# Graph attention over four head pairs: a loop written out, doubled weight buffer, all-neighbour sums in 60 of 64 steps

## The chip, the cores and the metric

The kernel runs on one core of a Trainium2 chip. The metric is the device time of one execution in microseconds (us), as the median of several runs. Lower is better. Five engines work side by side on the core, each with an instruction stream of its own: TensorE (PE in the profile, its weight loads as PEld), VectorE (DVE), ScalarE (ACT), GpSimd (POOL) and SyncE (SP, which here only issues DMAs). They meet at semaphores.

## The reference, cut to what matters

Four graph layers over 4096 nodes with 64 features run one after another, each followed by a residual sum and a layer norm. The change lies in the second, a graph attention with 8 heads of 8 features. `adj` is a 4096 x 4096 matrix of zeros and ones.

```python
feats = (X @ W).reshape(-1, H, D)                 # 4096 x 8 x 8
a_self  = einsum('nhd,hd->nh', feats, att_self)
a_neigh = einsum('nhd,hd->nh', feats, att_neigh)
scores = leaky_relu(a_self.T[:, :, None] + a_neigh.T[:, None, :], 0.2)
scores = scores + (-1e10 * (1.0 - A))[None, :, :]
attn = softmax(scores, axis=-1)
out = einsum('hij,jhd->ihd', attn, feats) + bias  # then relu
```

The exponential of a leaky sum splits by the sign of `a_self[i] + a_neigh[j]`: on either side it is a product of a factor of i and a factor of j. So the kernel needs, for every head, a 0/1 matrix "neighbour and positive" (the mask), the sum of weighted features under that mask, and the sum of the other side's weighted features over all neighbours, from which the masked part is subtracted.

## The kernel before, in words

**Stages.** The first layer streams `adj` in (until about 200 us of the span) and keeps it in SBUF as one byte per entry, `adj8`, 32 tiles of 128 x 4096. The attention follows, to about 804 us. The last two layers multiply with `adj8` again, in fp32, to the end.

**Attention.** Heads are taken in four pairs. A pair has 64 mask steps: step k belongs to head `k // 32` of the pair and to node tile `k % 32`. Three things happen in a step.

- One engine writes the comparison, 128 x 4096 bytes, into one of five mask buffers (`mask[k % RING]`). `on_dve(k)` says which: 25 of the 64 go to DVE (`compare`, L1097), 39 to ACT as a saturating sigmoid (L614).
- DVE ANDs the comparison with `adj8` in place (`conj`, L1088).
- PE multiplies the mask with the pair's weighted features `g`, split in three bf16 parts: 32 matmuls with 54 columns (L827), then 16 more for the sums over all neighbours (L835). The 32 row tiles of those sums are made in 64 halves, one a step; four halves fill one of two banks, which DVE empties (`evac_sd`, L1076).

A mask buffer comes free (`mask_free`) when PE has ended the 32 mask matmuls of its step; the writer of step k waits for step k - 5 (`buffer_free`). DVE runs all of it in one order written by hand (`steps`): in iteration k the comparison of step k, if it is DVE's, and then the AND of step k - 1.

**Between pairs.** DVE copies the pair's thresholds (`begin`, L1114), makes its first comparison, sums the last head's banks (`finish_head`, `evac_head`, L1067), which it may do when `sd_done` says that the pair's last all-neighbour half is done, copies the next pair's weighted features from `g_next` to `g` (L1120) and so releases PE (`g_loaded`). `finish_tail` and `combine` follow between the next pair's first steps. The next pair's features are made in mid-pair: DVE multiplies (`make_next`), ACT rounds (`cast_next`, L597) into `g_next`.

**Loops.** PE, ACT, DVE and SP each have a hardware loop over the pairs (`Fori`: L815, L619, L1166, L423). Addresses and semaphore targets inside come from registers, and each wait with a register is an instruction of its own. ACT's loop covers three pairs, the fourth is written out. In the fourth pair GpSimd divides the finished heads (`divide`, L375 and L376) after DVE has inverted the sums (L1176).

## Time and profile before

| | |
|---|---|
| median of three runs | 1128.5 us (1127.77 to 1130.58) |
| the profiled execution, its own time | 1128.42 us |
| its span, first to last instruction | 1126.6 us |
| DVE busy in the span | 941.6 us (84%) |
| ACT busy | 910.7 us (81%) |
| PE busy | 841.3 us (75%) |
| POOL busy | 88.5 us (8%) |
| chain that ended last | DVE 30%, PE 25%, ACT 17%, issue 14%, DMA 13% |

The shares are averages over stages with different limits. In the attention the interesting numbers are the busy times of DVE and ACT in one pair, and the idle time just ahead of an ACT instruction with what ended it.

### The profile page before, as it was taken

The numbers are of one execution on the slowest core, as the hardware profiler recorded it, in microseconds if no ns is written. First come the engines' busy times: TensorE is split into PE (matmuls) and PEld (weight loads), VectorE is DVE, ScalarE is ACT, GpSimd is POOL, SyncE is SP. The second block draws the span as 40 slices with busy tenths as digits, with TensorE's granted clock in tenths as the row PEclk, the third lists the DMA queues.
The fourth block names the chain that finished last, engine by engine and source line by source line (L and its number), as shares of the span: only waits on it lengthen the run. The fifth ranks groups of instructions, "written<-read, shape, count | busy, mean of one in ns | idle before, by whom it ended". The sixth has DMA issues, their size and how long they took to land.

```text
span 1126.6 us, 37721 instructions
## 1 busy us (share of the span) xinstructions
PE 841.3 (75%) x16966; PEld 764.3 (68%) x16966; DVE 941.6 (84%) x1048; ACT 910.7 (81%) x516; POOL 88.5 (8%) x270
## 2 busy tenths in 40 slices
PE   4777776566776766675767665767479999999996
PEld 4777775465765766675667665666458888887885
DVE  3555556899999999999999999999947776779898
ACT  3434344799999999999999997999758787887885
POOL 1444442000000000000000004010000000000000
PEclk7988988789798888987888977988779999999998
DMA  9999990500202001011010020010000000000001
GB/s 330 416 416 417 416 414 35 174 3 3 77 3 78 3 3 77 3 35 46 3 77 3 3 79 2 10 38 3 2 1 1 1 1 1 1 1 1 1 6 33
DMA packets 21744, 90.50 MB, mean 80 GB/s; under 512 B 11216, under 2 KB 11472, under 8 KB 12368
## 3 DMA queue, kind: packets, MB, share of 16 engines
q1 hardware_dynamic: 20688, 87.82, 19.7%
q8 instruction: 142, 2.33, 0.9%
q10 hardware_dynamic: 896, 0.20, 0.1%
q14 instruction: 18, 0.15, 0.0%
HBM read 85.79 MB, written 2.23 MB: 78 GB/s over the span
## 4 chain that ended last, share of the span: by engine, by line
DVE 30%; PE 25%; ACT 17%; issue 14%; DMA 13%; SPq 1%; DVEq 0%; ACTq 0%; POOL 0%; POOLq 0%
PE bank L864 17%; DMA big<-in_adj_dram 13%; ACT big L614 10%; DVE big L1088 9%; DVE big L1097 7%; ACT low L614 4%; PE bank L827 3%; DVE ring L1192 2%; DVE adj L938 2%; PE bank L878 2%; DVE low L1067 1%; PE bank L875 1%; DVE low L1088 1%; PE bank L835 1%; ACT ring L637 1%
## 5 line engine op out<-in xcount | busy, mean ns | idle before, releaser
L614 ACT ACTIVATE big<-big,low 128x4096 fp8e4<-128x4096 f32 x108 | 394.6, 3695 | 13.6 <-PE bank L827 11.1
L827 PE MATMUL bank<-low,big 128*128 128x54 bf16 x6656 | 240.9, 196 | 143.1 <-DVE big L1088 132.6
L827 PEld LDWEIGHTS bank<-low,big 128*128 128x128 fp8e4 x6656 | 220.0, 103 | 153.7 <-issue 152.8
L1088 DVE TENSOR_TENSOR big<-big,adj 128x1024 int32<-128x1024 int32 x208 | 255.1, 1251 | 6.7 <-ACT big L614 4.1
L864 PE MATMUL bank<-ring,rhs 128*128 128x512 f32 x1024 | 250.6, 400 | 10.3 <-ACT ring L637 5.4
L637 ACT ACTIVATE ring<-adj 128x2048 fp32r<-128x2048 fp8e4 x116 | 216.4, 1909 | 34.3 <-PE bank L864 34.2
L1097 DVE TENSOR_SCALAR big<-big,low 128x4096 uint8<-128x4096 f32 x100 | 234.7, 2347 | 1.2 <-DVE low L1114 0.7
L864 PEld LDWEIGHTS bank<-ring,rhs 128*128 128x128 f32 x1024 | 191.0, 191 | 54.7 <-ACT ring L637 6.7
L1192 DVE CAST ring<-adj 128x2048 fp32r<-128x2048 fp8e4 x140 | 169.3, 1224 | 42.3 <-PE bank L864 41.4
L614 ACT ACTIVATE low<-big,low 128x4096 fp8e4<-128x4096 f32 x48 | 177.3, 3693 | 0.0
L835 PE MATMUL bank<-low,adj 128*128 128x54 bf16 x4096 | 172.8, 197 | 5.4 <-issue 5.3
L835 PEld LDWEIGHTS bank<-low,adj 128*128 128x128 fp8e4 x4096 | 146.8, 102 | 6.6 <-issue 6.5
L938 DVE TENSOR_SCALAR_CACHE_REDUCE adj<-big 128x2048 uint8<-128x2048 f32 x32 | 73.2, 2286 | 76.9 <-DMA big<-in_adj_dram 76.8
L748 PE MATMUL bank<-low,adj 128*128 128x64 bf16 x3072 | 112.6, 204 | 6.7 <-issue 6.7
L748 PEld LDWEIGHTS bank<-low,adj 128*128 128x128 fp8e4 x3072 | 111.7, 106 | 7.4 <-issue 7.3
L827 PE MATMUL bank<-low 128*128 128x54 bf16 x1536 | 53.3, 193 | 46.1 <-DVE low L1088 44.7
L510 ACT ACTIVATE root<-deg 128x1 f32<-128x1 f32 x32 | 6.5, 203 | 94.0 <-DVE deg L944 94.0
L827 PEld LDWEIGHTS bank<-low 128*128 128x128 fp8e4 x1536 | 48.6, 101 | 49.6 <-issue 49.1
L505 ACT ACTIVATE adj<-big 128x2048 uint8<-128x2048 f32 x32 | 60.7, 1897 | 6.4 <-DMA big<-in_adj_dram 6.4
L1088 DVE TENSOR_TENSOR low<-low,adj 128x1024 int32<-128x1024 int32 x48 | 58.6, 1222 | 1.6
L739 PE MATMUL bank<-low,ident 128*128 128x64 f32 x64 | 14.8, 315 | 32.3 <-POOL low L458 32.3
L468 POOL MEMSET low<- 128x512 f32 x1 | 0.5, 524 | 453.0 <-DVE low L1120 453.0
(140 smaller groups left out, 550.9 us busy)
## 6 DMA issues: line engine op xcount, KB each, us to landing
big<-in_adj_dram SPq DMA_DIRECT2D x64, 1024.0 KB, 13.1
big<-scratch_rows SPq DMA_DIRECT2D x7, 2048.0 KB, 8.3
big<-scratch_rows SPq DMA_DIRECT2D x3, 512.0 KB, 4.2
feat<-in_x_dram SPq DMA_DIRECT2D x2, 512.0 KB, 5.8
scratch_x<-big SPq DMA_DIRECT2D x4, 256.0 KB, 2.8
big<-scratch_x SPq DMA_DIRECT2D x1, 1024.0 KB, 5.2
out_dram<-feat SPq DMA_DIRECT2D x8, 128.0 KB, 2.0
low<-in_L_gnn_weight_dram SPq DMA_DIRECT2D x8, 16.0 KB, 2.5
```

The costliest lines, as they stand in the source:

```text
L505: nc.scalar.activation(adj8[:, j, 0:NH], stage[2 * j % STAGES], ACT.Copy, scale=ONE_FP8, accum_out=deg2[:, 0, j:j + 1])\
L614: nc.scalar.activation(mask[k % RING].bitcast(FP8), s_row[e], ACT.Sigmoid, bias=k_cur[:, k:k + 1], scale=STEP, saturate=False).then_inc(cm ...
L637: nc.scalar.activation(slot(n), slot_source(n), ACT.Copy).then_inc(conv_act, 1)
L748: last = nc.tensor.matmul(bank[it // 8][:, (it % 8) * F:(it % 8 + 1) * F], adj8[:, j, it * P:(it + 1) * P].bitcast(FP8), z_part[:, j % 2, ...
L827: last = nc.tensor.matmul(bank[SUM_BANKS[e][it // PER_BANK]][:, c0:c0 + C3], m8[:, it * P:(it + 1) * P], g[:, jt, e, :, :].rearrange("p q ...
L835: last = nc.tensor.matmul(bank[4 + t // 2 % 2][:, t % 2 * C3:(t % 2 + 1) * C3].rearrange("p (m c) -> p m c", c=D + 1), adj8[:, j, t * P:(t ...
L864: last = nc.tensor.matmul(bank[c][:, :], rhs[:, j, :, :].rearrange("p e f -> p (e f)"), slot(n)[:, a, 512 * b:512 * (b + 1)], start=(j == ...
L878: last = nc.tensor.matmul(bank[c][:, k * P + a * F:k * P + (a + 1) * F], moved[:, m % 2, (2 * k + a) * P:(2 * k + a + 1) * P], fold[:, 0 i ...
L938: v.tensor_scalar(adj8[:, j, NH:2 * NH], stage[h % STAGES], ONE_FP8, 0.0, ALU.mult, ALU.add, accum_out=deg2[:, 1, j:j + 1]).then_inc(stage ...
L1088: v.tensor_tensor(m32, m32, a32, ALU.bitwise_and).then_inc(mask_ready, 1)
L1097: v.tensor_scalar(mask[k % RING].bitcast(U8), s_row[e], n_cur[:, k:k + 1], ONE_FP8, ALU.is_gt, ALU.mult)\
L1192: v.tensor_copy(slot(n), slot_source(n)).then_inc(conv_dve, 1)
```

## The change

The four pairs are written out on every engine in place of the loops, with constants in all waits. The two copies of `g` alternate by pair, so that ACT's rounding of the next pair goes straight into the half that PE will read: the copy L1120 and the semaphore `g_made` are gone, and ACT's third rounding signals `g_loaded` itself. The 64 halves of the all-neighbour sums are put into steps 0 to 59 (`sd_halves`; steps 14, 29, 44 and 59 take two), and `evac_sd` follows four steps after the step that ends a bank. `finish_head` now waits for `mask_free` of the head's last step rather than for `sd_done`. The share of DVE's comparisons is 25, 25, 25 and 24 in the four pairs; the last pair's other 40 are ACT's.

```diff
-DVE_SHARE = 25, 64
+DVE_SHARE = 25, 25, 25, 24
-def on_dve(k):
+def on_dve(pr, k):
-    part, whole = DVE_SHARE
-    return (k + 1) * part // whole > k * part // whole
+    return (k + 1) * DVE_SHARE[pr] // 64 > k * DVE_SHARE[pr] // 64
...
+SD_STEPS = 60
+def sd_halves(k):
+    return range(min(k, SD_STEPS) * 64 // SD_STEPS, min(k + 1, SD_STEPS) * 64 // SD_STEPS)
+def sd_step(m):
+    return next(k for k in range(64) if sd_halves(k).stop >= 4 * m + 4)
...
     def wait(self):
-        self.eng.wait_ge(self.sem, self.loop + self.n)
-        if self.passed is not None:
-            self.eng.sem_inc(self.passed, 1)
+        self.eng.wait_ge(self.sem, self.n)
...
             def cast_next(pr, q):
+                if q == 0:
+                    act.wait_ge(sd_done, HALF * pr)
                 act.wait_ge(g_left, 6 * pr + 4 + q)
-                ins = nc.scalar.activation(g_next[:, :, :, q, :], g_val[:, :, :, :], ACT.Copy)
-                ins.then_inc(g_cast if q < 2 else g_made, 1)
-            def pair_masks(pr, casts):
+                nc.scalar.activation(g[(pr + 1) % 2][:, :, :, q, :], g_val[:, :, :, :], ACT.Copy).then_inc(g_cast if q < 2 else g_loaded, 1)
+            for pr in range(PAIRS):
...
-            with act.Fori(0, PAIRS - 1) as pr:
-                chain.body(pr, 1)
-                pair_masks(pr, True)
-                chain.end(PAIRS - 1)
-            pair_masks(PAIRS - 1, False)
...
-            with pe.Fori(0, PAIRS) as pr:
+            def all_neighbours(pr, half):
+                t, first = half // 2, half % 2 * HALF
+                if half % 4 == 0:
+                    pe.wait_ge(sd_free, HALF * pr + t // 2 + 1)
+                for j in range(first, first + HALF):
...
+                if half % 4 == 3:
+                    last.then_inc(sd_done, 1)
+            for pr in range(PAIRS):
                 pe.wait_ge(g_loaded, pr + 1)
                 for k in range(STEPS):
                     pe.wait_ge(mask_ready, STEPS * pr + k + 1)
-                    pe.sem_inc(pe_passed, 1)
...
                     last.then_inc(mask_free, 1)
-                    if k % 4 == 0:
-                        pe.wait_ge(sd_free, HALF * pr + t // 2 + 1)
-                        pe.sem_inc(pe_passed, 1)
-                    for j in range(k % 2 * HALF, k % 2 * HALF + HALF):
...
+                    for half in sd_halves(k):
+                        all_neighbours(pr, half)
...
             def finish_head(pr, e):
-                dve.wait_ge(sd_done, HALF * pr + HALF // 2 * (e + 1))
+                dve.wait_ge(mask_free, RING + STEPS * pr + T * (e + 1))
                 evac_head(pr, e, 1)
             def begin(pr):
...
-                compare(pr, first)
+                compare(pr, first_of[pr])
                 finish_head(pr - 1, 1)
-                dve.wait_ge(g_made, pr)
-                v.tensor_copy(aux[:, 0:T * C3].bitcast(BF16), aux[:, T * C3:2 * T * C3].bitcast(BF16)).then_inc(g_loaded, 1)
...
-                    if k >= 7 and k % 4 == 3:
-                        evac_sd(pr, (k - 7) // 4)
+                    for m in range(HALF):
+                        if k == sd_step(m) + 4:
+                            evac_sd(pr, m)
...
-            with dve.Fori(0, PAIRS - 1) as pr:
-                chain.body(pr, 2 * 3 + 5)
+            for pr in range(PAIRS - 1):
                 steps(pr, 12, STEPS + 1, also=lambda k: make_next(pr, k))
                 begin(pr + 1)
-                steps(pr + 1, 0, 2)
-                evac_sd(pr, HALF - 1)
-                steps(pr + 1, 2, 4)
+                steps(pr + 1, 0, 4)
                 finish_tail(pr)
                 steps(pr + 1, 4, 12, also=lambda k: combine_last(pr, k))
...
             finish_head(PAIRS - 1, 1)
-            evac_sd(PAIRS - 1, HALF - 1)
             finish_tail(PAIRS - 1)
```

Three places show what moves. First PE, before, at the end of the loop's body (L827 are mask matmuls, L835 all-neighbour matmuls, REGISTER_ALU and ISA set and test registers):

```order
L827 MATMUL bank<-low,big 128x54 [waits mask_ready]
L827 MATMUL bank<-low,big 128x54 x31
L835 MATMUL bank<-low,adj 128x54 x16
L815 REGISTER_ALU
L815 COMPARE_AND_BRANCH
```

The same place in the change, steps 62 and 63 of a pair and the first step of the next (there L835 are the mask matmuls and L818 the all-neighbour ones):

```order
L835 MATMUL bank<-low,big 128x54 [waits mask_ready]
L835 MATMUL bank<-low,big 128x54 x31
L835 MATMUL bank<-low,big 128x54 [waits mask_ready]
L835 MATMUL bank<-low,big 128x54 x31
L835 MATMUL bank<-low,big 128x54 [waits mask_ready,g_loaded]
L835 MATMUL bank<-low,big 128x54 x17
L835 MATMUL bank<-low,big 128x54 [waits acc_free]
L835 MATMUL bank<-low,big 128x54 x13
L818 MATMUL bank<-low,adj 128x54 [waits sd_free]
```

The branch is gone, and the last four steps of a pair have no all-neighbour matmuls.

Second DVE between two pairs, before (L1088 AND, L1097 comparison, L1067 the head's sums, L1120 the copy of the features, L1076 an all-neighbour bank):

```order
L1088 TENSOR_TENSOR big<-big,adj 128x1024 [waits cmp_dve]
L1114 ISA [waits cmp_dve]
L1114 COPY low<-low 128x64
L1115 REGISTER_ALU
L1095 ISA [waits cols_ready]
L1096 ISA [waits row0_loaded]
L1097 TENSOR_SCALAR big<-big,low 128x4096 [waits mask_free]
L1067 TENSOR_REDUCE low<-bank 128x162 [waits sd_done]
L1067 TENSOR_REDUCE low<-bank 128x90
L1120 COPY low<-low 128x3456 [waits g_made]
L1085 ISA
L1088 TENSOR_TENSOR big<-big,adj 128x1024 [waits cmp_act]
```

and now (L1086 AND, L1095 comparison, L1065 the head's sums, L1074 an all-neighbour bank):

```order
L1074 TENSOR_REDUCE low<-bank 128x36 [waits sd_done]
L1086 TENSOR_TENSOR big<-big,adj 128x1024 [waits cmp_dve]
L1112 COPY low<-low 128x64 [waits cmp_dve]
L1095 TENSOR_SCALAR big<-big,low 128x4096 [waits mask_free,row0_loaded,cols_ready]
L1065 TENSOR_REDUCE low<-bank 128x162 [waits mask_free]
L1065 TENSOR_REDUCE low<-bank 128x90
L1086 TENSOR_TENSOR big<-big,adj 128x1024 [waits cmp_act] x2
```

The copy is gone, and the pair's last all-neighbour bank is emptied ahead of its last AND.

Third DVE in the last pair behind the inversion that releases GpSimd's division, before:

```order
L1176 RECIPROCAL low<-low 128x32x6
L1097 TENSOR_SCALAR big<-big,low 128x4096 [waits mask_free]
L1088 TENSOR_TENSOR big<-big,adj 128x1024 [waits cmp_act]
L1088 TENSOR_TENSOR big<-big,adj 128x1024 [waits cmp_dve]
L1088 TENSOR_TENSOR big<-big,adj 128x1024 [waits cmp_act]
```

and now:

```order
L1168 RECIPROCAL low<-low 128x32x6
L1086 TENSOR_TENSOR big<-big,adj 128x1024 [waits cmp_act]
L1095 TENSOR_SCALAR big<-big,low 128x4096 [waits mask_free]
L1086 TENSOR_TENSOR big<-big,adj 128x1024 [waits cmp_act]
L1086 TENSOR_TENSOR big<-big,adj 128x1024 [waits cmp_dve]
```

With 24 comparisons in 64 steps, step 12 goes to ACT and DVE's next comparison is that of step 13, so an AND comes first.

## Rows read from the trace of the kernel before

**Rows 1.** Busy time by stretch: pair 0, pair 2, pair 3, last layers; PEclk is the granted clock.

```profile
core 0: us, PE busy (x) PEld busy (x) DVE busy (x) ACT busy (x) POOL busy (x), PEclk, DMA share, GB/s
211.00:356.00 145.00, 97.33 (x2949) 94.48 (x2950) 140.67 (x115) 144.04 (x43) 0.00 (x0) 0.84 0.10 37
...
503.00:650.00 147.00, 100.85 (x3072) 96.90 (x3072) 144.90 (x127) 144.22 (x44) 0.00 (x0) 0.85 0.08 32
650.00:799.00 149.00, 99.25 (x3031) 95.61 (x3028) 147.95 (x122) 141.00 (x40) 17.61 (x7) 0.84 0.07 25
845.00:1126.00 281.00, 270.46 (x1345) 225.26 (x1344) 221.69 (x314) 223.10 (x172) 0.00 (x0) 0.99 0.02 4
```

**Rows 2.** Groups of ACT in pair 2: busy, mean ns, idle before, releasers.

```profile
L614 ACT ACTIVATE big<-big,low 128x4096 fp8e4<-128x4096 f32 x27 | 98.6, 3695 | 2.5 <-PE bank L827 1.8 <-ACT low L601 0.3 <-ACT big L614 0.3
L597 ACT ACTIVATE low<-low 128x1152 bf16<-128x1152 f32 x3 | 3.5, 1154 | 0.0
```

**Rows 3.** Timeline of ACT: start, length, line, count, and in brackets idle before.

```profile
286.62 3.71 ACT L614 ACTIVATE big<-big,low 128x4096 fp8e4<-128x4096 f32 x1 [0.34 <-ACT big L614]
...
355.70 0.26 ACT L601 ACTIVATE low<-low 128x64 f32 x1 [0.56 <-ACT big L614]
356.29 10.91 ACT L614 ACTIVATE big<-big,low 128x4096 fp8e4<-128x4096 f32 x3 [0.34 <-ACT low L601]
...
372.61 7.31 ACT L614 ACTIVATE big<-big,low 128x4096 fp8e4<-128x4096 f32 x2 [1.80 <-PE bank L827]
...
519.82 7.31 ACT L614 ACTIVATE big<-big,low 128x4096 fp8e4<-128x4096 f32 x2 [1.85 <-PE bank L827]
...
649.79 0.26 ACT L601 ACTIVATE low<-low 128x64 f32<-128x64 f32 x1 [0.25 <-ACT big L614]
650.27 10.91 ACT L614 ACTIVATE big<-big,low 128x4096 fp8e4<-128x4096 f32 x3 [0.22 <-ACT low L601]
...
666.29 7.31 ACT L614 ACTIVATE big<-big,low 128x4096 fp8e4<-128x4096 f32 x2 [1.51 <-PE bank L827]
...
691.10 3.71 ACT L614 ACTIVATE big<-big,low 128x4096 fp8e4<-128x4096 f32 x1 [3.10 <-PE bank L827]
697.67 3.71 ACT L614 ACTIVATE big<-big,low 128x4096 fp8e4<-128x4096 f32 x1 [2.86 <-PE bank L827]
...
730.40 3.71 ACT L614 ACTIVATE big<-big,low 128x4096 fp8e4<-128x4096 f32 x1 [0.22 <-ACT big L614]
```

**Rows 4.** The loop's line on PE's sequencer: ns min/median/max, first and last start.

```profile
L815 PEldq COMPARE_BRANCH  x4: 83/5688/6282, 359.7 to 803.4; - x4
```

**Rows 5.** Timeline of PE behind the first branch back.

```profile
366.01 0.93 PE L827 MATMUL bank<-low,big 128*128 128x54 bf16 x17 [5.82 <-DVE big L1088]
369.31 1.02 PE L827 MATMUL bank<-low,big 128*128 128x54 bf16 x15 [2.38 <-issue]
```

**Rows 6.** Groups of DVE in pair 2.

```profile
L1088 DVE TENSOR_TENSOR big<-big,adj 128x1024 int32<-128x1024 int32 x52 | 62.2, 1221 | 1.2 <-ACT big L614 0.6 <-DVE low L1067 0.3
...
L1120 DVE COPY low<-low 128x3456 bf16<-128x3456 bf16 x1 | 1.1, 1052 | 0.0
```

**Rows 7.** Timeline of DVE and POOL in the last pair, around the division.

```profile
683.15 2.26 DVE L1097 TENSOR_SCALAR big<-big,low 128x4096 uint8<-128x4096 f32 x1
683.33 4.81 POOL L375 TENSOR_TENSOR feat<-feat,low 128x1536 f32<-128x1536 f32 x1 [25.13 <-DVE low L1176]
...
685.32 9.58 DVE L1088 TENSOR_TENSOR big<-big,adj 128x1024 int32<-128x1024 int32 x3
688.32 4.24 POOL L376 TENSOR_TENSOR feat<-feat,b_b 128x1536 f32<-128x1536 f32 x1 [0.18 <-POOL feat L375]
...
694.04 3.22 POOL L475 TENSOR_SCALAR low<-low 128x64 f32<-128x64 f32 x1 [0.22 <-POOL low L474]
```

**Rows 8.** Timeline of PE and DVE at the end of the attention.

```profile
803.36 0.60 PE L835 MATMUL bank<-low,adj 128*128 128x54 bf16 x16
804.00 1.01 DVE L1067 TENSOR_REDUCE low<-bank 128x162 f32<-128x486 f32 x2 [1.59 <-PE bank L835]
804.93 0.26 DVE L1076 TENSOR_REDUCE low<-bank 128x36 f32<-128x108 f32 x1
```

More of the change, by code:

```diff
@@ L36, with dve_compares, act_compares, __init__ @@
 RING = 5
-DVE_SHARE = 25, 64
-def on_dve(k):
-    part, whole = DVE_SHARE
-    return (k + 1) * part // whole > k * part // whole
+DVE_SHARE = 25, 25, 25, 24
+def on_dve(pr, k):
+    return (k + 1) * DVE_SHARE[pr] // 64 > k * DVE_SHARE[pr] // 64
+def dve_compares(pr, k):
+    return sum(DVE_SHARE[:pr]) + sum(on_dve(pr, m) for m in range(k))
+def act_compares(pr, k):
+    return 64 * pr + k - dve_compares(pr, k)
+SD_STEPS = 60
[3 more added lines that the diff above has]
+    return next(k for k in range(64) if sd_halves(k).stop >= 4 * m + 4)
 class Chain:
-    def __init__(self, eng, sem, passed=None):
-        self.passed = passed
-        self.eng, self.sem, self.n, self.loop = eng, sem, 0, 0
+    def __init__(self, eng, sem):
+        self.eng, self.sem, self.n = eng, sem, 0
     def __call__(self, ins):
@@ L64, in do @@
         self.wait()
-    def body(self, i, per):
-        self.start, self.per, self.loop = self.n, per, i * per
-    def end(self, count):
-        assert self.n - self.start == self.per, (self.n - self.start, self.per)
-        self.n, self.loop = self.start + self.per * count, 0
 def graph_layers(nc, x, adj, w0, b0, w1, att_self, att_neigh, bias1, w2, out, sc_rows, sc_x):
@@ L154, in graph_layers @@
         mask = [big[:, 2 * N + N // 4 * r:2 * N + N // 4 * (r + 1)] for r in range(4)] + [mask_4[:, :]]
-        g = aux[:, 0:T * C3].bitcast(BF16).rearrange("p (t e q c) -> p t e q c", t=T, e=2, q=3)
-        g_next = aux[:, T * C3:2 * T * C3].bitcast(BF16).rearrange("p (t e q c) -> p t e q c", t=T, e=2, q=3)
+        g = [aux[:, T * C3 * u:T * C3 * (u + 1)].bitcast(BF16).rearrange("p (t e q c) -> p t e q c", t=T, e=2, q=3) for u in range(2)]
         TF = T * F
@@ L422, in _ @@
             sp.dma_start(s_row[1], s_of_head[1:2, :].to_broadcast([P, N])).then_inc(row_loaded[1], 16)
-            with sp.Fori(1, PAIRS) as pr:
+            for pr in range(1, PAIRS):
                 for e in range(2):
                     sp.wait_ge(row_free[e], 2 * pr)
-                    sp.dma_start(s_row[e], s_of_head[bass.ds(2 * pr + e, 1), :].to_broadcast([P, N])).then_inc(row_loaded[e], 16)
+                    sp.dma_start(s_row[e], s_of_head[2 * pr + e:2 * pr + e + 1, :].to_broadcast([P, N])).then_inc(row_loaded[e], 16)
             sp.wait_ge(row_free[0], 2 * PAIRS)
@@ L1056, in _ @@
             v.tensor_scalar(fac[:, 0, :, :], fac[:, 0, :, :], 0.0, 1.0 - SLOPE, ALU.min, ALU.mult).then_inc(exp_in, 1)
-            mine_of = [on_dve(k) for k in range(STEPS)]
-            nd, na = sum(mine_of), STEPS - sum(mine_of)
             dve.wait_ge(last_cols_made, 2)
@@ L1088, in conj @@
                 v.tensor_tensor(m32, m32, a32, ALU.bitwise_and).then_inc(mask_ready, 1)
-            first = mine_of.index(True)
+            first_of = [next(k for k in range(STEPS) if on_dve(pr, k)) for pr in range(PAIRS)]
             def compare(pr, k):
                 e = k // T
-                if k % T == mine_of[e * T:].index(True):
+                if not any(on_dve(pr, m) for m in range(e * T, k)):
                     dve.wait_ge(row_loaded[e], row_of(pr, e))
@@ L1107, in finish_head, with steps @@
             def finish_head(pr, e):
-                dve.wait_ge(sd_done, HALF * pr + HALF // 2 * (e + 1))
+                dve.wait_ge(mask_free, RING + STEPS * pr + T * (e + 1))
                 evac_head(pr, e, 1)
             def begin(pr):
-                v.tensor_copy(n_cur, n_cols[:, 0, bass.ds(2 * pr, 2), :].rearrange("p h t -> p (h t)")).then_inc(cols_ready, 1)
+                v.tensor_copy(n_cur, n_cols[:, 0, 2 * pr:2 * pr + 2, :].rearrange("p h t -> p (h t)")).then_inc(cols_ready, 1)
                 dve.wait_ge(cols_ready, pr + 1)
-                compare(pr, first)
+                compare(pr, first_of[pr])
                 finish_head(pr - 1, 1)
-                dve.wait_ge(g_made, pr)
-                v.tensor_copy(aux[:, 0:T * C3].bitcast(BF16), aux[:, T * C3:2 * T * C3].bitcast(BF16)).then_inc(g_loaded, 1)
-            def steps(pr, k0, k1, done=(first,), also=None):
+            def steps(pr, k0, k1, also=None):
                 for k in range(k0, k1):
-                    if k < STEPS and mine_of[k] and k not in done:
+                    if k < STEPS and on_dve(pr, k) and (pr == 0 or k != first_of[pr]):
                         compare(pr, k)
```

70 lines of the change are left out of this document (29 added, 41 removed).

## The prediction, made before the run

> **What bounds the kernel now.** I read the busy times by stretch first, because the change touches the attention alone, 211 to 804 us of the span. In each pair of heads two engines are busy nearly all the time: in pair 2, which lasts 147.0 us, DVE 144.90 and ACT 144.22 [rows 1]. PE is busy 100.85 us, so PE has room, and the layers after 845 us, where PE is busy 270 of 281 us, only start earlier or later. Two engines this full can't be told apart by their shares, so I went on to what ended the idle time of each. ACT's groups in pair 2 lose 1.8 us to PE and next to nothing else [rows 2]. DVE's idle pieces end with ACT, or with its own sums [rows 6]. So ACT sets the pace and DVE follows closely. ACT's work agrees: three thresholds back to back take 10.91 us, neighbours overlapping by (3 x 3.695 - 10.91) / 2 = 0.09, so one costs 3.61 us [rows 2, 3]. Then 39 x 3.61 + 3 x 1.06 for the roundings (1.154 less 0.09) = 144.0 us, and the rest of the 147.0 is idle time.
>
> ACT's timeline says where that idle time lies [rows 3]. Between pairs it has 0.56 + 0.34 us; in mid-pair, where it changes to the second head's row, 0.34; and some 16 us into pairs 1, 2 and 3 it waits 1.80, 1.85 and 1.51 us for PE. In pair 3 it waits another 3.10 and 2.86 us near 691 to 700 us.
>
> **Why PE is late at a pair's start.** The loop's line on PE's sequencer has the answer. Of four branches back, three are taken, and the median took 5688 ns against 83 for the one that wasn't [rows 4]. PE idles 5.82 us, issues 17 matmuls and stops again for 2.38 us, "issue", with nothing in the program to wait for [rows 5]. That hole alone is longer than ACT's wait of 1.80 us that follows it. Code that isn't there yet is my reading of both rows. The Trainium skill ("Runtime: NRT & Kernel Launch", Instruction fetch mechanics) says that prefetch is sequential, and that a taken branch to a page outside the two held must fetch it first; by that the late start and the hole both vanish in straight code and the sum below stands, while the row by itself would also allow that the hole stays.
>
> **The change, part by part.**
>
> - *Written-out pairs, PE.* Three late starts go. What ACT waited, 1.80 + 1.85 + 1.51 = 5.16 us, goes whole if PE gains more than that each time. The hole is 2.38 us, and the rest of the branch comes on top. With each wait goes an overlap of 0.09. Together -5.4 us. Bounds: 0 (code is late as before) and -5.4.
> - *Written-out pairs, ACT.* The last pair, already outside the loop, shows the new price: 0.25 + 0.22 between pairs instead of 0.56 + 0.34, and 0.22 instead of 0.34 in mid-pair [rows 3]. Two boundaries inside the loop save 0.43 each, three mid-pairs 0.12 each, and the entry of pair 0 about 0.1: -1.3 us. Bounds 0 and -1.3.
> - *The copy of the features* (1.05 us on DVE, three times [rows 6]). It stood between the head's sums and the AND that lets PE start. ACT is the pace, so by itself it counts 0; but without it DVE could not follow. DVE's 144.90 becomes 143.85, and ACT's pair without waits becomes 144.0 + 0.7 = 144.7. That leaves DVE 0.85 us a pair for its own small waits, where it had 2.1 us of idle time. This is the tight place of the forecast, and the second rival prices it.
> - *Rounding into the other half.* The same three instructions of 1.154 us in the same steps; 0. The added wait for `sd_done` of earlier pairs is met long before step 18; behind it on ACT stand all its later thresholds, so if it were not, it would cost what it waits.
> - *All-neighbour sums in 60 steps.* No matmul is added. Four steps of 64 have 16 more, 0.60 us by the last group of the attention [rows 8], and PE has 46 us a pair to spare: 0. At the end of the attention DVE waits 1.59 us for PE's last work, of which those 16 matmuls are the end, and empties one more bank, 0.26 us [rows 8]. Both now lie before the last AND: about -0.45 and -0.25, together -0.7.
> - *One comparison from DVE to ACT in the last pair.* DVE loses 2.3 us, which is cover; ACT gains 3.6 us, which is on the path: +3.6.
> - *SP's loop.* Its six loads of a row wait for rows that come free half a pair before they are needed: 0.
> - *GpSimd's division in the last pair.* When POOL ran its two big instructions, three ANDs took 9.58 us instead of 3 x 1.14 [rows 7], so DVE lost 6.2 us, and ACT's waits of 3.10 and 2.86 followed [rows 3]. The two instructions stay. What moves is the AND of step 11, which now runs ahead of the comparison: that mask is done before the clash, and ACT's next but one buffer is the first to be late. Counting DVE's instructions from the inversion (AND 1.14, comparison 2.26, AND 1.14, 6.2 lost) step 12's AND ends 10.7 us after it, as before, and ACT asks for that buffer later than it asked for step 11's; I make it some 5.5 us of waits instead of 5.96: -0.5. Bounds: -3.3, if the AND that goes first escapes one of the two, and +3.2, if POOL's third long instruction (3.22) also holds DVE.
>
> The Trainium skill ("SBUF — State Buffer", Who interferes with whom) speaks against the lower end: of DVE and GpSimd whoever comes first holds the shared port pair for a whole instruction and the other blocks, a comparison too. By it each of POOL's two instructions still holds one of DVE's and the term stays at -0.5; by the row, in which the comparison ran at its usual 2.26 us beside POOL, it could be -3.3.
>
> **The sum**, against the profiled execution's own 1128.42 us (the median of the runs is 1128.5, so nothing is to be corrected): -5.4 - 1.3 - 0.7 + 3.6 - 0.5 = -4.3. **1124.1 us.** A measurement of this kernel tells 0.3%, 3.4 us, from no change, so the bound between "faster" and "the same" lies at 1125.1, close to the forecast.
>
> **The rivals.**
>
> - *DVE takes over.* With the waits for PE gone, ACT runs ahead by 1.8 us and finds its next buffers not yet ANDed: the wait only moves from step 6 to steps in the teens and twenties, where DVE also makes the next features. For it: DVE had 2.1 us of idle time in 147.0, and if all of that is needed, its pair takes 143.85 + 2.1 = 146.0 us instead of 144.7. Against it: DVE's idle pieces that are named end with ACT [rows 6]. Price 1.3 us in pairs 1 and 2: 1126.7.
> - *The lighter clash.* The AND goes first and the comparison runs beside POOL unharmed, as it did [rows 7]: 3.3 us less lost on DVE, 1121.3 with the term at its lower end. Against it: the number of POOL's instructions is the same.
> - *Slower: code on PE.* PE's program is now four times as long, and all of it is new code. If the hole of 2.38 us [rows 5] belongs to first use of code rather than to the branch, it can fall anywhere in a pair. It decides as soon as it falls on a step where ACT's buffer is ready less than 2.4 us ahead. With 1 us to spare that is 1.4 us, once in each of four pairs, 5.6 us: 1129.7, slower than before. Against it: inside the loop, where PE also runs through 64 steps of straight code, ACT has no such wait [rows 3].
> - *The change doesn't do what it says.* PE's late start stays because DVE, not the branch, releases PE: ACT's 5.4 us stay, and 1124.1 + 5.4 = 1129.5. Against it stands the hole that no semaphore explains [rows 5].
>
> **How the numbers follow.** The forecast has 0.53, with a range of its own of 1122.6 to 1125.6 (the -0.5 of the clash may be off by one, and small waits in pairs 1 and 2 may cost up to one). DVE takes over: 0.24. The lighter clash: 0.13. The two that end near 1129.6: 0.10 together. The range reaches from just under the lighter clash to just above DVE's case, 1120.8 to 1127.8, and leaves out a little over one in ten for the slow cases and the tails. Faster by over 0.3%: three quarters of the forecast's 0.53, the lighter clash, and a little of DVE's case, 0.55. Within 0.3%: the rest of the forecast, most of DVE's case and the greater part of the last two, 0.39. Slower by over 0.3%: only if one of the last two costs over 2 us more than priced, 0.06.
>
> **What would show it.** Right: no branch on PE's sequencer, PE's first matmuls of pairs 1 to 3 right behind the AND that releases them and no hole behind 17 of them; no wait of ACT for PE in the first 20 us of a pair; pairs 0, 1 and 2 all near 144.7 us; in the last pair 40 thresholds and waits for PE of 5 to 6 us around POOL's division; the head's last sums waiting for PE about 1.1 instead of 1.59 us. Wrong: waits of ACT for PE at steps 12 to 24 of pairs 1 and 2, which would be DVE's case; a pair 3 with waits well under 5 us or over 7; or "issue" holes on PE in mid-pair with ACT waiting behind them.

## The result and the profile after

The changed kernel takes **1121.8 us** (median of five runs, 1119.56 to 1123.26) against 1128.5; the ratio is 0.9927, with a 95% interval of 0.9904 to 0.9949. The forecast was 1124.1 with a range of 1120.8 to 1127.8. So the sign was right and the median lies in the range, but the gain is larger than forecast: by the ratio 5.8 to 10.8 us, where the sum said 4.3. Taken from the 1128.4 us that the sum starts from, the ratio stands for 1120.2 us, just below the range.

The profiled execution took 1120.08 us, 8.3 less than that of before. The table cuts both spans at the same five places (us; "opening" is the stretch from the first transposition behind the attention until 40 big matmuls, L864 in both kernels, have been issued, which is the start of the 41st).

| stretch | before | after | difference |
|---|---|---|---|
| start to ACT's first threshold | 211.01 | 210.13 | -0.88 |
| first threshold to the last head's sums | 592.99 | 587.96 | -5.03 |
| to the first transposition | 13.21 | 13.02 | -0.19 |
| the opening | 30.94 | 28.68 | -2.26 |
| the rest | 278.46 | 278.51 | +0.05 |
| span | 1126.6 | 1118.3 | -8.3 |

ACT's waits in the attention (211 to 800 us) of the kernel after, in the view of what each engine waited for: total us, times, longest. The kernel before had 11.1 us in 5 waits for PE; one of 4.3 and one of 0.3 are left, both in the last pair.

```profile
ACT big L618 <- PE bank L835: 4.3, 1, 4.3
ACT big L618 <- ACT big L618: 1.0, 4, 0.5
ACT low L618 <- PE bank L835: 0.3, 1, 0.3
```

ACT's timeline of the kernel after: mid-pair 0, the change from pair 0 to pair 1, that from pair 2 to pair 3, the division, and mid-pair 3. (L618 are thresholds, L607 is the copy of the pair's columns.)

```profile
285.86 3.71 ACT L618 ACTIVATE big<-big,low 128x4096 fp8e4<-128x4096 f32 x1 [0.46 <-ACT big L618]
...
350.68 3.69 ACT L618 ACTIVATE big<-big,low 128x4096 fp8e4<-128x4096 f32 x1
354.49 0.26 ACT L607 ACTIVATE low<-low 128x64 f32<-128x64 f32 x1
354.77 10.91 ACT L618 ACTIVATE big<-big,low 128x4096 fp8e4<-128x4096 f32 x3
365.59 3.69 ACT L618 ACTIVATE low<-big,low 128x4096 fp8e4<-128x4096 f32 x1
369.19 7.29 ACT L618 ACTIVATE big<-big,low 128x4096 fp8e4<-128x4096 f32 x2
...
643.21 0.26 ACT L607 ACTIVATE low<-low 128x64 f32<-128x64 f32 x1
643.50 7.31 ACT L618 ACTIVATE big<-big,low 128x4096 fp8e4<-128x4096 f32 x2
...
687.54 3.71 ACT L618 ACTIVATE big<-big,low 128x4096 fp8e4<-128x4096 f32 x1 [4.33 <-PE bank L835]
691.54 3.71 ACT L618 ACTIVATE low<-big,low 128x4096 fp8e4<-128x4096 f32 x1 [0.29 <-PE bank L835]
...
720.63 10.91 ACT L618 ACTIVATE big<-big,low 128x4096 fp8e4<-128x4096 f32 x3 [0.17 <-ACT big L618]
```

Against [rows 3]: the threshold at 369.19, 14.4 us into pair 1, follows the one before without a gap, where 1.80 us stood. From the last threshold of a pair (350.68 + 3.69 = 354.37) to the first of the next (354.77) pass 0.40 us; before, 0.56 + 0.26 + 0.34 = 1.16.

PE's timeline at the start of pair 1 in the kernel after, to be held against [rows 5]. The matmuls come in full groups of 32 and 16, each right behind the AND it waits for, and the hole behind 17 of them is gone. (The first two groups are still pair 0's last steps.)

```profile
356.62 0.98 PE L835 MATMUL bank<-low,big 128*128 128x54 bf16 x32 [2.42 <-DVE big L1086]
357.93 0.97 PE L835 MATMUL bank<-low,big 128*128 128x54 bf16 x32 [0.33 <-DVE big L1086]
362.56 1.60 PE L835 MATMUL bank<-low,big 128*128 128x54 bf16 x32 [3.66 <-DVE big L1086]
363.98 0.90 PE L818 MATMUL bank<-low,adj 128*128 128x54 bf16 x16
```

PE's waits for "issue" in the attention, kernel before. The same view of the kernel after has no such line. Of the 22 places three lie behind the branches back, the holes of 2.38, 2.11 and 1.62 us; the other 19, 9.8 us together, are spread over all four pairs, two of them in pair 0, ahead of any branch back.

```profile
PE bank L827 <- issue: 10.6, 13, 2.4
PE bank L835 <- issue: 5.3, 9, 1.1
```

Busy times by pair (columns as in [rows 1]) in the kernel after: pairs 1 and 2, pair 3, the end of the attention, the opening.

```profile
355.00:499.00 144.00, 98.95 (x3072) 95.58 (x3072) 143.40 (x126) 143.71 (x43) 0.00 (x0) 0.87 0.09 32
499.00:643.00 144.00, 103.58 (x3072) 99.90 (x3072) 143.40 (x126) 143.80 (x43) 2.24 (x1) 0.82 0.09 32
643.00:793.00 150.00, 99.86 (x3072) 96.31 (x3072) 145.99 (x120) 144.95 (x43) 15.89 (x6) 0.85 0.07 25
793.00:807.00 14.00, 3.06 (x64) 2.92 (x64) 11.84 (x19) 8.75 (x6) 0.00 (x0) 0.50 0.00 0
807.00:837.00 30.00, 17.93 (x82) 14.20 (x83) 17.44 (x29) 16.57 (x21) 0.00 (x0) 0.78 0.00 1
```

DVE's 143.40 beside ACT's 143.71 of 144.0 us: the two engines are now full together.

### The profile page after: what moved, and what is told of

It reads as the page before. It is cut to its first block and busy times, and to the rows that moved or that the text cites. A ratio compares the mean times of both kernels' runs of the same rounds, so it can differ in the third digit from the quotient of the medians.

```text
span 1118.3 us, 36169 instructions
## 1 busy us (share of the span) xinstructions
PE 842.3 (75%) x16966; PEld 766.1 (69%) x16966; DVE 936.3 (84%) x1044; ACT 913.4 (82%) x517; POOL 89.1 (8%) x270
## 3 DMA queue, kind: packets, MB, share of 16 engines
q8 instruction: 133, 2.18, 0.8%
## 5 line engine op out<-in xcount | busy, mean ns | idle before, releaser
L618 ACT ACTIVATE big<-big,low 128x4096 fp8e4<-128x4096 f32 x112 | 408.7, 3695 | 5.4 <-PE bank L835 4.3
L835 PE MATMUL bank<-low,big 128*128 128x54 bf16 x6656 | 241.9, 197 | 141.0 <-DVE big L1086 138.5
L835 PEld LDWEIGHTS bank<-low,big 128*128 128x128 fp8e4 x6656 | 220.6, 103 | 152.3 <-DVE big L1086 129.3
L1086 DVE TENSOR_TENSOR big<-big,adj 128x1024 int32<-128x1024 int32 x208 | 251.9, 1233 | 5.8 <-ACT big L618 4.2
L864 PE MATMUL bank<-ring,rhs 128*128 128x512 f32 x1024 | 249.0, 398 | 10.3 <-ACT ring L634 5.4
L1095 DVE TENSOR_SCALAR big<-big,low 128x4096 uint8<-128x4096 f32 x96 | 227.7, 2372 | 0.5 <-PE bank L835 0.4
L864 PEld LDWEIGHTS bank<-ring,rhs 128*128 128x128 f32 x1024 | 190.3, 190 | 54.4 <-ACT ring L634 6.7
L818 PE MATMUL bank<-low,adj 128*128 128x54 bf16 x4096 | 170.8, 199 | 0.0
L618 ACT ACTIVATE low<-big,low 128x4096 fp8e4<-128x4096 f32 x45 | 166.2, 3694 | 0.3 <-PE bank L835 0.3
L818 PEld LDWEIGHTS bank<-low,adj 128*128 128x128 fp8e4 x4096 | 147.5, 103 | 0.1
L835 PE MATMUL bank<-low 128*128 128x54 bf16 x1536 | 53.9, 195 | 46.4 <-DVE low L1086 46.3
L835 PEld LDWEIGHTS bank<-low 128*128 128x128 fp8e4 x1536 | 48.7, 102 | 50.2 <-DVE low L1086 50.2
L1086 DVE TENSOR_TENSOR low<-low,adj 128x1024 int32<-128x1024 int32 x48 | 58.7, 1223 | 2.6 <-ACT low L618 1.2
L878 PE MATMUL bank<-low,moved 128*128 128x64 f32 x256 | 34.8, 264 | 0.7 <-ACT moved L676 0.7
```

What stands on the lines that cost most here:

```text
L618: nc.scalar.activation(mask[k % RING].bitcast(FP8), s_row[e], ACT.Sigmoid, bias=k_cur[:, k:k + 1], scale=STEP, saturate=False).then_inc(cm ...
L818: last = nc.tensor.matmul(bank[4 + t // 2 % 2][:, t % 2 * C3:(t % 2 + 1) * C3].rearrange("p (m c) -> p m c", c=D + 1), adj8[:, j, t * P:(t ...
L835: last = nc.tensor.matmul(bank[SUM_BANKS[e][it // PER_BANK]][:, c0:c0 + C3], m8[:, it * P:(it + 1) * P], g[pr % 2][:, jt, e, :, :].rearran ...
L864: last = nc.tensor.matmul(bank[c][:, :], rhs[:, j, :, :].rearrange("p e f -> p (e f)"), slot(n)[:, a, 512 * b:512 * (b + 1)], start=(j == ...
L878: last = nc.tensor.matmul(bank[c][:, k * P + a * F:k * P + (a + 1) * F], moved[:, m % 2, (2 * k + a) * P:(2 * k + a + 1) * P], fold[:, 0 i ...
L1086: v.tensor_tensor(m32, m32, a32, ALU.bitwise_and).then_inc(mask_ready, 1)
```

## Experiments

Each run is compared with the kernel before on the same chip; ratios are to it. Spans and stretches are those of each kernel's one profiled execution.

**How far the kernels scatter.** Both were run again unchanged.

> The changed kernel once more, unchanged. Theory (the attention is paced by ScalarE and is the same each time; what the opening of the last layers takes depends on the clock that TensorE happens to be granted there): first mask to the sums of the last head 588.0 us again within 0.3, but the stretch from TensorE's first transposition of x2 (811.1 us in the first profile) to the gapless matmuls (835.4) differs by up to 2 us from the 24.3 us there, with the granted clock. Rival (straight code speeds up the last layers too, where the kernel before took 26.5 us): 24.3 us again within 0.3. Ratio to the kernel before 0.993.

> The kernel before once more, unchanged, for its profile. Theory (what the opening of the last layers takes depends on where TensorE's granted clock happens to rise in it, and not on the change): first mask to the last head's sums 593.0 us again within 0.3, and the stretch from the first transposition of x2 to the fortieth of the big matmuls anywhere between 27.6 and 31.5 us, the ends seen in six profiles so far (30.9 in the first profile of this kernel). Rival (the loop slows the opening down): 30.9 again within 0.3.

The changed kernel: 1120.85 us (1117.71 to 1123.27), ratio 0.9922 (0.9904 to 0.9941), span 1116.9. The kernel before: one execution, 1129.93, span 1128.2. From the first to the end of the last threshold ACT takes 587.9 and 588.1 us in the two profiles of before, 582.6 and 582.4 in those of after; that is repeatable. The end of the attention is less so: from the last threshold to the last head's sums pass 5.09 and 6.00 us before, 5.34 and 5.16 after, so that the whole stretch takes 592.99 and 594.15 us before, 587.96 and 587.53 after. Both lie outside the 0.3 us that the two expectations allowed. The opening is not repeatable either: 30.94 and 28.69 before, 28.68 and 27.66 after. Nor is the start of the attention: 211.01 and 213.54 against 210.13 and 210.22.

**PE's loop alone.** Kernel before with one line changed: TensorE's loop is written out, every other engine keeps its own.

```diff
-            with pe.Fori(0, PAIRS) as pr:
+            for pr in range(PAIRS):
```

> The kernel before with TensorE's loop over the pairs written out and nothing else; copy, single feature buffer and the other loops stay. Theory (the branch back makes TensorE late and ScalarE waits for it): no wait of ScalarE for TensorE 16 us into pairs 1, 2 and 3 (1.80, 1.85, 1.51 before), so -4.5 to -5.4 us in the attention. Rival (VectorE, with its copy still there, binds as soon as TensorE is in time): ScalarE waits later in the same pairs and -2 us are left.

Measured: 1126.02 us (1123.67 to 1129.93, 12 runs), ratio 0.9977 (0.9962 to 0.9993). ACT's timeline of that kernel has no wait for PE at a pair's start any more. What it does have lies at the division:

```profile
687.35 3.71 ACT L614 ACTIVATE big<-big,low 128x4096 fp8e4<-128x4096 f32 x1 [4.50 <-PE bank L827]
693.84 3.71 ACT L614 ACTIVATE big<-big,low 128x4096 fp8e4<-128x4096 f32 x1 [2.78 <-PE bank L827]
```

PE's "issue" in the attention falls from 15.9 us to 0.2:

```profile
PE bank L835 <- issue: 0.2, 1, 0.2
```

At the start of pair 1 PE now idles 4.26 us instead of 5.82 ahead of its first matmuls, and no hole follows. So PE's loop, and no DVE work, made PE late: that is shown. Whether the branch did it or the targets in registers, which went with it, the run does not tell apart, nor whether PE waited for code. The attention shrinks from 592.99 to 590.80 us, by 2.2 only of the 5.2 that were waited, as the rival said: the waits at the division grow from 5.96 to 7.28 us, three small ones of 0.13 to 0.27 appear, and some goes at the end, where ACT's last threshold is followed by the last head's sums after 5.89 instead of 5.09 us (6.00 in the second profile of before).

**ACT's loop alone.** Kernel before with ScalarE's loop written out and its counting of passed waits removed (the loop's lines of the edit):

```diff
-            with act.Fori(0, PAIRS - 1) as pr:
-
-                chain.body(pr, 1)
+            for pr in range(PAIRS - 1):
                 pair_masks(pr, True)
-                chain.end(PAIRS - 1)
             pair_masks(PAIRS - 1, False)
```

> The kernel before with ScalarE's loop written out and its semaphore increments behind the waits taken away, and nothing else. Theory (shorter bookkeeping brings ScalarE sooner to a buffer that TensorE still holds): idle time of 0.4 us instead of 1.16 and 1.13 between pairs, but the waits for TensorE behind them grow by the same 0.7, so about -1 us in all, from the entry and the mid-pairs. Rival (ScalarE's own bookkeeping is on the path by itself): -2.6 us.

Measured: 1129.78 us, ratio 1.0007 (0.9998 to 1.0015): nothing. ACT's timeline at the start of pair 1 says why: the change of pair takes 0.41 us, and the wait that follows has grown from 1.80 to 2.09.

```profile
355.25 0.26 ACT L601 ACTIVATE low<-low 128x64 f32<-128x64 f32 x1
355.54 10.91 ACT L612 ACTIVATE big<-big,low 128x4096 fp8e4<-128x4096 f32 x3
366.36 3.69 ACT L612 ACTIVATE low<-big,low 128x4096 fp8e4<-128x4096 f32 x1
372.14 7.31 ACT L612 ACTIVATE big<-big,low 128x4096 fp8e4<-128x4096 f32 x2 [2.09 <-PE bank L822]
```

The other two waits there are 2.18 and 2.48 instead of 1.85 and 1.51. From the first threshold to the end of the last ACT still takes 587.05 us, 0.9 less, and the end of the attention 1.4 more (6.47 instead of 5.09, where the second profile of before has 6.00). As long as PE is late, most of what ACT's bookkeeping gives back goes into longer waits for PE, and the runs show no gain. PE's "issue" halves in this run, though PE's loop stays:

```profile
PE bank L822 <- issue: 6.7, 6, 2.0
PE bank L830 <- issue: 1.2, 3, 0.5
```

The three holes behind the branches are still there, 2.02, 1.77 and 1.77 us; the places elsewhere shrink from 9.8 us to 2.3. Why an edit on ACT does that is open.

**The copy put back.** The changed kernel with a copy of the weighted features (1.05 us, into the half that nobody reads yet) at the place in `begin` where the old one stood.

```diff
                 finish_head(pr - 1, 1)
+                dve.wait_ge(g_loaded, pr + 1)
+                u = pr % 2
+                v.tensor_copy(aux[:, T * C3 * (1 - u):T * C3 * (2 - u)].bitcast(BF16), aux[:, T * C3 * u:T * C3 * (u + 1)].bitcast(BF16))
```

> A copy of 1.05 us on VectorE goes back between two pairs, in the place where the kernel before had one, three times. Theory (ScalarE paces, and VectorE has room for it): no wait of ScalarE for TensorE at step 6 of a pair, 0 to +1 us in all. Rival (VectorE is the pace): +3.2 us, 1.05 a pair.

Measured: 1126.53 us (1124.85 to 1126.87), ratio 0.9967 (0.9956 to 0.9979), against 0.9922 for the changed kernel beside it. DVE is the reason; its busy time in pair 2 of this kernel (columns as above):

```profile
500.00:645.00 145.00, 102.95 (x3083) 99.40 (x3084) 144.90 (x127) 144.43 (x44) 0.53 (x1) 0.84 0.08 32
```

DVE is full, 144.90 of 145.0. The delay reaches ACT in pieces: pairs 1 and 2 last 145.4 and 144.7 us instead of 144.4 each, and the wait at the division is 5.17 + 0.30 instead of 4.33 + 0.29. Attention: 590.28 us, 2.3 more than in the first profile of the changed kernel and 2.75 more than in its second, which is above the theory's 0 to 1 and below the rival's 3.2. Dropping the copy is therefore about half of what the attention gained. The ratios differ by 0.0045, about 5 us, and so by more than the attention's 2.3 to 2.75; in this one profile the opening is 31.47 us, 2.8 to 3.8 longer than in the changed kernel's two, a difference within the swing that profiles of all these kernels show (below).

**The smaller parts.** Two runs undo one number each: the all-neighbour sums over all 64 steps (with the last bank emptied where it was before), and 25 comparisons on DVE in the last pair too.

```diff
-SD_STEPS = 60
+SD_STEPS = 64
```

> The changed kernel with the all-neighbour sums spread over all 64 steps again; a pair's last bank is emptied in the next pair's third step, or behind the last head's sums. Theory (spreading was worth little: TensorE has room, and its last four steps without these matmuls run at the lower clock): first mask to the last head's sums 588.0 us within 0.5, the wait ahead of them 1.6 us instead of 1.85, one more bank of 0.26 us behind it. Rival (the 60 steps are what keeps ScalarE from waiting at a pair's start): +2 us or more, with waits of ScalarE at step 6.

```diff
-DVE_SHARE = 25, 25, 25, 24
+DVE_SHARE = 25, 25, 25, 25
```

> The changed kernel with 25 comparisons for VectorE in the last pair too, so 39 thresholds for ScalarE there. Theory (ScalarE gets 3.6 us back but waits longer around GpSimd's division, because a comparison comes ahead of the AND behind the inversion and VectorE has 2.3 us more to do; the kernel before with only TensorE's loop written out waited 4.5 + 2.78 us there against 4.33 + 0.29 of the changed kernel): waits of 6.5 to 7 us there, and first mask to the last head's sums within 1.5 us of 588.0. Rival (the clash costs the same whatever the order): waits of 4.6 us and 584.5 us.

Measured: 1122.14 us, ratio 0.9935 (0.992 to 0.9949), and 1120.72, ratio 0.9926 (0.9906 to 0.9946). Neither differs from the changed kernel's 0.9922. With 64 steps the last threshold is followed by the last head's sums after 4.57 us, against 5.34 and 5.16 in the changed kernel's two profiles, and then one more bank of 0.26 us is emptied: nothing shows that the 60 steps save time at the end. The 4.57 us are not the 64 steps' doing alone, since the late division below, with 60, has 4.57 too. With 25 comparisons ACT has one threshold less, 3.6 us, and waits 3.21 + 2.87 = 6.08 us instead of 4.62 at the division, between theory and rival; the attention is 1.7 to 2.1 us shorter in the profile, more than the 1.5 that the theory allowed, and the runs do not show it. In the profile, then, the change's 24 comparisons in the last pair are a loss.

**The division.** First it was put late: the inversion at iteration 40 of the last pair instead of before iteration 12.

> The inversion that releases GpSimd's division runs in iteration 40 of the last pair instead of ahead of iteration 12. Theory (VectorE has caught up by then, and ScalarE's next buffers have been free for some microseconds): GpSimd's two long instructions still hold VectorE for some 6 us, but ScalarE's waits of 4.33 + 0.29 us shrink to under 1: -4 us. Rival (a hold of VectorE costs the same wherever it falls): 0, with waits of 4 to 6 us near step 40.

Measured: 1121.72 us, ratio 0.9925 (0.9909 to 0.994); the waits move to 752 to 756 us and are 3.01 + 0.43. The clash moved with the division, so its place alone is worth little: the waits are not under 1 us as the theory said, nor 4 to 6 as the rival said, the attention is 586.1 us in the profile, 1.4 to 1.9 less, and the runs show nothing. The next kernel pulls GpSimd's two long instructions apart, with the inversion at iteration 24:

```diff
-        def divide(eng, chain, h0, h1):
+        def divide(eng, chain, h0, h1, later=None):
...
+            if later is not None:
+                later()
...
-            divide(nc.gpsimd, chain, 0, H - 2).then_inc(divided, 1)
+            divide(nc.gpsimd, chain, 0, H - 2, later=lambda: pool.wait_ge(mask_ready, STEPS * (PAIRS - 1) + 46)).then_inc(divided, 1)
```

> GpSimd's division in two parts far from each other: VectorE inverts in iteration 24 of the last pair, GpSimd multiplies then, and adds the bias once step 45 is ANDed. Theory (each part holds VectorE for some 3 us; in the late inversion 6 us of hold left 3.44 us of waits, so ScalarE's buffers bear about 2.6 us): waits of ScalarE under 1.2 us in all, and first mask to the last head's sums 584.5 to 585.5 us instead of 588.0. Rival (each part costs ScalarE its whole hold): waits of 5 us and more, 588 us.

Measured: 1118.92 us (1115.11 to 1120.55), ratio 0.9904 (0.9882 to 0.9927). DVE's timeline around the two pieces, and POOL's:

```profile
705.74 4.97 DVE L1097 TENSOR_SCALAR big<-big,low 128x4096 uint8<-128x4096 f32 x1
...
753.43 2.35 DVE L1097 TENSOR_SCALAR big<-big,low 128x4096 uint8<-128x4096 f32 x1
755.69 2.35 DVE L1088 TENSOR_TENSOR big<-big,adj 128x1024 int32<-128x1024 int32 x2
...
758.14 4.35 DVE L1088 TENSOR_TENSOR big<-big,adj 128x1024 int32<-128x1024 int32 x1
```

```profile
704.84 3.73 POOL L381 TENSOR_TENSOR feat<-feat,low 128x1536 f32<-128x1536 f32 x1 [129.41 <-DVE low L1172]
753.66 7.76 POOL L384 TENSOR_TENSOR feat<-feat,b_b 128x1536 f32<-128x1536 f32 x1 [45.09 <-DVE big L1088]
```

DVE still loses 4.97 - 2.35 = 2.6 and 4.35 - 1.22 = 3.1 us, but 50 us apart, and ACT never waits for PE in this pair: here the ring of five masks swallows about 3 us of delay if it has time to recover, and not 6 at once. The attention takes 583.8 us. The runs alone do not set this kernel apart from the changed one, since the two intervals overlap.

**The opening.** Idle matmuls on PE (512 columns each, into a bank that is not in use), issued ahead of the first transposition, to keep the clock from falling in PE's pause of 13 us. First 40 of them, then 54.

```diff
+            keep_busy(40)
             pe.wait_ge(folds_ready, 1)
```

> Forty idle matmuls of 512 columns on an unused bank are put ahead of the last layers' first transposition, in TensorE's pause of 13 us. Their results are not used. Theory (the opening of the last layers is slowed by TensorE's lower clock after that pause): the four matmuls of a transposition there take 0.65 us instead of 1.08, the eight of a product 1.05 instead of 2.07, the stretch from the first transposition to the gapless matmuls 21 to 22 us instead of 24.3: -2 to -3 us. Rival (VectorE's and ScalarE's chain sets that stretch): within 0.5 us.

> Idle matmuls in TensorE's pause ahead of the last layers again, 54 instead of 40, so that they end within about 1 us of the first transposition instead of 3.87 us ahead of it; results not used. Theory (what slows the opening is the granted clock, which had fallen again 1.8 us ahead of it): granted clock 2.4 GHz from the first transposition on, four of its matmuls in 0.65 us instead of 1.08, and first transposition to the fortieth big matmul 25 to 26.5 us where nine profiles show 27.7 to 31.5. Rival (the opening's length follows VectorE and ScalarE): 27.7 us or more.

With 40: 1120.46 us, ratio 0.9923 (0.9907 to 0.9938), no gain. With 54: 1118.14 us (1117.33 to 1119.57), ratio 0.9901 (0.9879 to 0.9923), an interval that overlaps the changed kernel's; the gain is read from the profile. PE's timeline with 40:

```profile
797.79 9.39 PE L764 MATMUL bank<-adj 128*128 128x512 fp8e4 x40
811.05 1.09 PE L708 MATMUL bank<-ident,feat 128*128 128x128 f32 x4 [3.87 <-DVE feat L1007]
812.82 2.07 PE L895 MATMUL bank<-low,x_tr 128*128 128x128 f32 x8 [0.69 <-ACT x_tr L625]
```

and with 54:

```profile
799.06 12.83 PE L764 MATMUL bank<-adj 128*128 128x512 fp8e4 x54
812.32 0.63 PE L708 MATMUL bank<-ident,feat 128*128 128x128 f32 x4 [0.42 <-DVE feat L1007]
813.63 1.16 PE L895 MATMUL bank<-low,x_tr 128*128 128x128 f32 x8 [0.69 <-ACT x_tr L625]
```

With a pause of 3.87 us the first work behind it runs at half speed, as without idle matmuls (8 products take 2.07 us); with 0.42 us they take 1.16. Granted clock (the number behind POOL's count) from 805 to 813 and 813 to 817 us, in the changed kernel:

```profile
805.00:813.00 8.00, 1.20 (x5) 0.83 (x5) 7.79 (x14) 2.16 (x4) 0.00 (x0) 0.50 0.00 0
813.00:817.00 4.00, 2.59 (x10) 2.20 (x11) 1.82 (x4) 1.30 (x3) 0.00 (x0) 0.50 0.02 4
```

and with 54 idle matmuls:

```profile
805.00:813.00 8.00, 7.52 (x36) 3.33 (x34) 7.72 (x14) 1.58 (x4) 0.00 (x0) 1.00 0.00 0
813.00:817.00 4.00, 1.96 (x11) 1.64 (x12) 3.20 (x7) 1.88 (x4) 0.00 (x0) 1.00 0.00 0
```

So the opening starts at 1.2 GHz in the changed kernel, as it does before, and at 2.4 GHz with 54. The opening then takes 25.64 us, where it takes 27.66 to 31.48 in the twelve profiles of the other kernels described so far, those made from the kernel before and those from the changed one alike. Its length follows the clock granted within it: the mean over the opening is 0.72 to 0.73 in the six profiles at 30.9 to 31.5 us, 0.80 in the five at 28.7, 0.83 in the one at 27.66, and 0.95 with the 54 idle matmuls.

**Both together.** The split division and the 54 idle matmuls in the changed kernel.

> This is the changed kernel with both edits that won alone: the inversion at step 24 of the last pair with GpSimd's bias step put behind step 45's comparison, and 54 idle matmuls ahead of the first transposition. Theory (the two gains lie in different stretches and add): no wait of ScalarE for TensorE in the last pair, the attention near 584 us, the stretch from the first transposition to the 40th big matmul near 25.6 us, and a span near 1,114 us; ratio to the kernel before 0.985 to 0.989. Rival (one takes the other's gain: in the split version TensorE comes to the end of the attention in another state, so the idle matmuls don't hold the clock): an opening of 28 us or more, span 1,117 us or more, ratio 0.990 or above.

Measured: **1115.35 us** (1112.37 to 1116.35), ratio 0.9874 (0.9851 to 0.9896); span 1113.6, attention 583.65, opening 25.66. The gains add in the profile, and this version beats the kernel before; its interval also lies below the changed kernel's, 0.9904 to 0.9941.

## Why the prediction was right in kind and too small

By its own terms, from the first profile of each kernel (us, added before rounding):

| term | predicted | measured |
|---|---|---|
| PE's late starts | -5.4 | -5.4 |
| ACT's bookkeeping | -1.3 | -2.7 |
| the end of the attention | -0.7 | +0.1 |
| the 40th threshold | +3.6 | +3.6 |
| the clash with GpSimd | -0.5 | -1.3 |
| sum | -4.3 | -5.8 |

- **PE's late starts: right.** The three waits are gone whole (5.16, with three overlaps of 0.09), the "issue" lines are gone, and writing out the loop on PE alone takes the waits away. The prediction read the late start and one hole; the 19 other "issue" places it did not see, and none of ACT's three waits hangs on them. That PE waited for code remains the prediction's reading: no run tests it apart from the rest of the loop. The prediction rightly said that this needs DVE to follow: with the copy back, 2.3 to 2.75 us of the gain are lost.
- **ACT's bookkeeping: the step that took "the new price" from the last pair failed.** The term is -2.7 us where -1.3 was forecast with -1.3 as its bound. That pair was outside the loop, but it still had 0.25 + 0.22 us of idle time, which were taken as the floor. In straight code with constant targets the changes of pair cost 0.40 instead of 1.16, 1.13 and 0.73 from threshold to threshold, together -1.8 where -0.86 was forecast, the third among them, for which nothing was forecast. The entry of pair 0 lost 0.6 (ACT's gaps of 0.31 and 0.35 there are now 0.04 and 0.02), not 0.1, and the mid-pairs 0.27 of the forecast 0.36, since that of pair 0 grew to 0.46.
- **The end of the attention: the gain is not there in the first profiles.** Up to the last head's sums they are 0.26 us longer, and behind them, where a bank less is emptied, 0.19 shorter. The 16 matmuls and the bank were taken off the last wait, but the wait is now ended by the mask matmuls, and it did not shrink to 1.1 us. DVE and PE at the end of the changed kernel:

```profile
794.99 3.06 PE L835 MATMUL bank<-low,big 128*128 128x54 bf16 x64 [2.17 <-DVE big L1086]
...
798.09 2.15 DVE L1065 TENSOR_REDUCE low<-bank 128x162 f32<-128x486 f32 x4 [1.85 <-PE bank L835]
```

  PE's last 64 matmuls take 3.06 us, and the stretch 793 to 807 us has a granted clock of 0.50, 1.2 GHz; before, the last 32 mask matmuls took 0.96 us, and DVE waited 1.59 instead of 1.85 [rows 8]. So the same work costs more there at the lower clock. That the missing all-neighbour matmuls let the clock fall is not shown: the late division has none of them in its last steps either, and DVE waits 1.07 us there. Nor is the sign settled, since in the second profiles the end up to the sums is 0.84 us shorter than in the kernel before (5.16 against 6.00, DVE's wait 1.7 against 2.5).
- **The clash: the right count, a lighter end.** DVE and POOL in the last pair of the changed kernel, against [rows 7]:

```profile
675.37 1.16 DVE L1086 TENSOR_TENSOR big<-big,adj 128x1024 int32<-128x1024 int32 x1
676.45 4.97 DVE L1095 TENSOR_SCALAR big<-big,low 128x4096 uint8<-128x4096 f32 x1
681.34 5.74 DVE L1086 TENSOR_TENSOR big<-big,adj 128x1024 int32<-128x1024 int32 x2
```

```profile
675.54 3.72 POOL L381 TENSOR_TENSOR feat<-feat,low 128x1536 f32<-128x1536 f32 x1 [102.43 <-DVE low L1168]
679.34 5.40 POOL L382 TENSOR_TENSOR feat<-feat,b_b 128x1536 f32<-128x1536 f32 x1
```

  The comparison takes 4.97 us instead of 2.35: POOL's first instruction, already running, holds it, and the second holds an AND, so DVE loses 2.6 + 3.4 = 6.0 us, as against 6.2 before. The rival that the comparison would run beside POOL unharmed is refuted; the waits were 4.62 us against the forecast's 5.5, a little under the 5 to 6 that were to show it right. The Trainium skill ("SBUF — State Buffer", Who interferes with whom) says that between GpSimd and a DVE instruction in a two-port mode, which a `tensor_scalar` like the comparison can enter, the one that issues first has the shared ports for the whole instruction and the other blocks: the 4.97 us agree, and the comparison's 2.26 us before was the case in which DVE came first.
- **What the sum left out: the step that put everything behind the attention at nothing failed.** "The layers after 845 us only start earlier or later" is true of the last 278.5 us, but the 30 us ahead of them vary: -2.3 of the profile's -8.3 is the opening, in which both kernels start at 1.2 GHz and get to 2.4 at different places. The swing hangs on the clock, as the mean clock of each opening and the two runs that hold it show. Nothing shows that the change shortens the opening: four profiles of the kernel before and its variants have 28.67 to 31.24 us, eight of the changed kernel and its variants without 54 idle matmuls 27.66 to 31.48. As far as the record goes, this part of the profile's gain is luck.

The rival in which DVE takes over did not happen: no wait in pairs 1 and 2, which last 144.4 us each, against 144.7 forecast. The slower rival, code on PE, fell too: no "issue" on PE in the attention. The measured terms give 1128.4 - 5.8 = 1122.7 us. The median is 0.9 lower, and the ratios of the two measurements, 0.9927 and 0.9922, stand for 8.2 and 8.8 us. In short: the path was right, two terms were sized too small (ACT's bookkeeping and the clash), one gain did not show (the end), and one stretch was put at nothing. **Still open** is which part of the remaining 2.5 to 3 us belongs to the change and which to the end of the attention, the opening and the end of the load stage.

## What to carry to other kernels

Look for "issue" on an engine just behind its loop's branch, and for another engine that waits a few microseconds later: if the two match, straight code is worth the waits, but only as much as the next engine has room, so take work off that one in the same edit. A ring of buffers swallows a few microseconds of contention at a time (about 3 here): pull two long GpSimd instructions apart before moving them both. And if a stage begins behind a pause of TensorE, compare the time of its first matmuls with the same ones later: a factor of nearly two, here 2.07 us against 1.05 for eight products, means that the stage also pays for the lower clock. Such a stage scatters from run to run, so do not read a change elsewhere from it.

## What the runs showed of the hardware that was not expected

- A taken branch back on PE's sequencer is followed by a second stop: the three took 5.4, 6.0 and 6.3 us (the 5688 ns of [rows 4] are the median of all four), and each time, 17 matmuls on, came a hole of 1.6 to 2.4 us. The branches of ACT's and DVE's loops, whose bodies are far shorter (44 and 127 engine instructions in pair 2 against PE's 3072, [rows 1]), took 40 to 67 ns in the same trace. In the eleven profiles of kernels with PE's loop written out, four times as long a program, "issue" in the attention is 0 in nine, 0.2 us in one and 1.9 us in one (the copy put back), against 15.9 us in 22 places and, in the second profile of before, 20.5 us in 19, one of them the stop at a branch itself.
- A few idle matmuls only help if they last: 40 of them, ending 3.87 us before the work, gain nothing, and 54, ending 0.42 us before it, shorten the opening to 25.6 us.
- GpSimd can be the one that waits: its second instruction, set off beside DVE's comparison, took 7.76 us instead of 4.24 before and 5.40 in the change; a comparison and two ANDs of DVE ran first, and the next AND then took 3.1 us longer.
